# Edge-attribute products of a graph layer moved to the early stages and kept in memory

**Profile.** How to read it: one execution, slowest core, us unless ns; L and a number is a source line. 1 busy time by engine, 2 the same in 40 slices (tenths; PEclk the granted TensorE clock), 3 DMA queues, 4 the chain that set the end, 5 groups by cost and what they waited for, 6 DMA issues and landing times. The chain is left out here.

```text
span 2559.1 us, 35898 instructions
## 1 busy us (share of the span) xinstructions
PE 1938.4 (76%) x7586; PEld 1153.6 (45%) x7599; DVE 1392.4 (54%) x3308; ACT 793.2 (31%) x1894; POOL 925.0 (36%) x939
## 2 busy tenths in 40 slices
PE   5580069689499699994849999999997598545593
PEld 2230023245254344443428888888885354323251
DVE  5765467556200365881247777777775473221465
ACT  0210024300211100551137777777775000201000
POOL 0188055075000274640014444444442000057470
PEclk9795589889699899997979999999999799755797
DMA  1110456265490274753044444444441560110471
GB/s 52 56 44 7 100 174 181 55 192 163 160 351 1 92 224 135 207 148 132 0 146 130 141 142 142 141 141 141 142 138 66 198 224 1 33 25 7 125 205 52
DMA packets 158746, 308.14 MB, mean 120 GB/s; under 512 B 52201, under 2 KB 70136, under 8 KB 158037
## 3 DMA queue, kind: packets, MB, share of 16 engines
q0 software_dynamic: 65392, 195.72, 25.9%
q1 hardware_dynamic: 89836, 107.81, 13.1%
q10 hardware_dynamic: 3449, 3.81, 0.5%
HBM read 245.58 MB, written 61.60 MB: 120 GB/s over the span
## 5 line engine op out<-in xcount | busy, mean ns | idle before, releaser
L740 POOL DMA_INDIRECT gb<-d_ts,srcI x168 | 161.4, 961 | 347.4 <-ACTq L1220 253.1
L1035 PE MATMUL psum<-gb,oh 128*128 128x512 f32 x504 | 281.5, 649 | 0.0
L1552 ACT ACTIVATE units<-psum,bkvc,gkvc 128x128 f32<-128x128 f32 x632 | 229.5, 473 | 1.0 <-PE psum L1510 0.8
L740 POOL DMA_INDIRECT sg<-d_tes,srcI x84 | 79.5, 946 | 318.0 <-POOLq L222 292.7
L1012 DVE TENSOR_TENSOR gb<-gb,wt 128x512 f32<-128x512 f32 x252 | 172.5, 685 | 0.2 <-issue 0.2
L1457 POOL DMA_INDIRECT d_lgd<-lg,oslot x79 | 79.6, 1008 | 257.0 <-DVE lg L1608 252.4
L1324 PE MATMUL psum<-msgs,marks 128*128 128x512 f32 x336 | 169.1, 628 | 3.5 <-DVE msgs L1285 2.5
L1010 DVE TENSOR_SCALAR oh<-lane,dloc 128x128 f32<-128x128 f32 x252 | 73.9, 293 | 154.2 <-PE psum L1035 99.8
L1453 POOL DMA_INDIRECT gkv<-d_tkv,osrc x79 | 76.9, 973 | 217.7 <-POOLq L1395 185.9
L1032 PEld LDWEIGHTS psum<-wt,oh 128*128 128x128 f32 x504 | 93.4, 195 | 115.7 <-issue 114.7
L1241 ACT ACTIVATE msgs<-t,srt 128x128 f32<-128x128 f32 x252 | 78.2, 388 | 202.5 <-DVE t L1269 191.7
(11 more groups left out here) (324 smaller groups left out, 4300.8 us busy)
## 6 DMA issues: line engine op xcount, KB each, us to landing
d_vd<-zeros SPq DMA_DIRECT2D x7, 3072.0 KB, 24.2
gb<-d_vd SPq DMA_DIRECT2D x21, 1024.0 KB, 5.5
W<-in_L_gnn_W SPq DMA_DIRECT2D x2, 4096.0 KB, 19.5
spread<-d_dlocd SPq DMA_DIRECT2D x6, 896.0 KB, 6.0
h3r<-d_h3d SPq DMA_DIRECT2D x84, 64.0 KB, 3.4
ea<-in_edge_attr SPq DMA_DIRECT2D x78, 64.0 KB, 1.8
Wqkv<-in_L_gnn_Wqkv SPq DMA_DIRECT2D x1, 3072.0 KB
d_h3d<-h SPq DMA_DIRECT2D x21, 128.0 KB, 2.3
```

The lines of the kernel that those rows point to most:

```text
L740: g.indirect_dma_start(buf[:, t % ring, :], None, table[:, :], bass.IndirectOffsetOnAxis(ap=index[:, t:t + 1], axis=0)).then_inc(got[t % r ...
L1035: pe.matmul(e.acc[:, bass.ds(blk * D, D)], e.oh[:, u, :], e.gb2[:, u, :], start=False, stop=True, skip_group_check=True).then_inc(used, 1)
L1552: i = a.activation(e.units[:, (4 * k + c) * P:(4 * k + c + 1) * P], e.ps[3 + k][:, c * P:(c + 1) * P], ACT.Relu, scale=e.gkvc[:, 4 * k + c ...
```

**Timings so far.**

| what | value |
|---|---|
| time, median of 3 | 2558.46 us (2556.69 to 2561.3) |
| the profiled execution | 2560.84 us, span 2559.1 us |
| TensorE matmul busy, whole span | 1938.4 us (76%) |
| VectorE, ScalarE, GpSimd busy | 1392.4, 793.2, 925.0 us |
| edge stage: six first-weight products (L1500 to L1502), mean of one | 395 to 405 ns |
| edge stage: low half of the attributes on VectorE (L1598) x79 | 22.4 us |
| DMA traffic | 308.14 MB, mean 120 GB/s |

**Task.**

```python
def _mlp(x, W1, b1, g, be, W2, b2):
    hdn = x @ W1 + b1
    hdn = _ln(hdn) * g + be
    hdn = jax.nn.relu(hdn)
    return hdn @ W2 + b2
...
kv_in = jnp.concatenate([h[src], edge_feat], axis=-1)      # 512 + 128 columns
k = _mlp(kv_in, hk_W1, hk_b1, hk_g, hk_be, hk_W2, hk_b2).reshape(-1, NH, HEAD)
v = _mlp(kv_in, hv_W1, hv_b1, hv_g, hv_be, hv_W2, hv_b2).reshape(-1, NH, HEAD)
q = _mlp(h, hq_W1, hq_b1, hq_g, hq_be, hq_W2, hq_b2).reshape(-1, NH, HEAD)
logits = jnp.sum(q[dst] * k, axis=-1) / np.float32(np.sqrt(HEAD))
```

**Change tried.** A new class computes, for each tile of edges, the product of its attributes with both networks' attribute weights in plain float32, and stores 128 x 1024 values to a table in memory. Tiles 0 to 39 are done in `scatter_records` behind the queries, keys and values; tiles 40 to 78 in `load_sorted`. The edge stage loads the stored tile and adds the gathered node part to it. Some buffers of the early stages share memory with others to make room.

```diff
@@ -19,6 +19,8 @@
 EP, EC = 125, 80
 NT = EDGES // P + 1 + NB
 ET = -(-EDGES // P)
+EK = 2
+EFIRST = 40
 U = 4
 NI = NT // U
 IS = 6
...
@@ -459,7 +461,74 @@
             sp.wait_ge(self.stored[k], 16 * len(range(k, 2 * NB, self.SLOTS)))
 
 
-def scatter_records(e, nodes):
+class EdgeProducts:
+
+
+    OUT = 3
+
+    def __init__(self, e):
+        self.e = e
+        self.turned, self.copied, self.summed, self.taken = (
+            e.sem(f"ew_{f}") for f in ("turned", "copied", "summed", "taken"))
+        self.stored = [e.sem(f"ew_stored{k}") for k in range(self.OUT)]
+
+    def turn(self, pe, t):
+        e = self.e
+        if t >= 2:
+            pe.wait_ge(self.copied, t - 1)
+        pe.transpose(e.ps[4 + t % 2][:, 0:P], e.eaAll[:, t % EFIRST, :], e.ident[:, :]).then_inc(self.turned, 1)
+
+    def tensor(self, pe, first, last):
+        e = self.e
+        pe.wait_ge(e.eaAll_in, 16 if last < ET else 16 * 3)
+        pe.wait_ge(e.eaW1_in, 16 * EK)
+        self.turn(pe, first)
+        for t in range(first, last):
+            if t + 1 < last:
+                self.turn(pe, t + 1)
+            pe.wait_ge(self.copied, t + 1)
+            for k in range(EK):
+                g = EK * t + k
+                if g >= 2:
+                    pe.wait_ge(self.taken, g - 1)
+                pe.matmul(e.ps[6 + g % 2][:, :], e.eaT[:, t % 2, :], e.eaW1[:, k * D:(k + 1) * D], start=True,
+                          stop=True).then_inc(self.summed, 1)
+
+    def scalar(self, a, first, last):
+        e = self.e
+
+        def copy(t):
+            a.wait_ge(self.turned, t + 1)
+            if t >= 2:
+                a.wait_ge(self.summed, EK * (t - 1))
+            a.activation(e.eaT[:, t % 2, :], e.ps[4 + t % 2][:, 0:P], ACT.Copy).then_inc(self.copied, 1)
+
+        copy(first)
+        for t in range(first, last):
+            if t + 1 < last:
+                copy(t + 1)
+            for k in range(EK):
+                g = EK * t + k
+                a.wait_ge(self.summed, g + 1)
+                if k == 0 and t >= self.OUT:
+                    a.wait_ge(self.stored[t % self.OUT], 16 * (t // self.OUT))
+                a.activation(e.ewout[:, t % self.OUT, k * D:(k + 1) * D], e.ps[6 + g % 2][:, :],
+                             ACT.Copy).then_inc(self.taken, 1)
+
+    def sync(self, sp, first, last):
+        e = self.e
+        for t in range(first, last):
+            sp.wait_ge(self.taken, EK * (t + 1))
+            sp.dma_start(e.eaw[t * P:(t + 1) * P, :], e.ewout[:, t % self.OUT, :]).then_inc(self.stored[t % self.OUT], 16)
+        if last < ET:
+            sp.wait_ge(self.turned, last)
+            for tile, src in e.attribute_rest:
+                sp.dma_start(tile, src).then_inc(e.eaAll_in, 16)
+        for k in range(self.OUT):
+            sp.wait_ge(self.stored[k], 16 * len(range(k, last, self.OUT)))
+
+
+def scatter_records(e, nodes, products):
 
 
     nc = e.nc
...
@@ -477,14 +546,18 @@
         @block.tensor
         def _(pe):
             nodes.tensor(pe)
+            pe.wait_ge(nodes.taken, 3 * NB)
+            products.tensor(pe, 0, EFIRST)
 
         @block.scalar
         def _(a):
             nodes.scalar(a)
+            products.scalar(a, 0, EFIRST)
 
         @block.sync
         def _(sp):
             nodes.sync(sp)
+            products.sync(sp, 0, EFIRST)
 
         @block.vector
         def _(v):
...
@@ -560,6 +633,7 @@
             a.wait_ge(across, 1)
             for k, tile in enumerate((e.osrc, e.odst, e.oslot)):
                 a.activation(tile[:, :], e.ps[3][:, k * ET:(k + 1) * ET], ACT.Copy).then_inc(ordered, 1)
+            products.scalar(a, EFIRST, ET)
             a.wait_ge(ordered, 3)
 
         @block.sync
...
@@ -579,6 +653,7 @@
                 if c >= 2:
                     sp.wait_ge(read, c - 1)
                 sp.dma_start(e.spread[:, c % 2, :], flat[:, c * C:(c + 1) * C].to_broadcast([P, C])).then_inc(back[c % 2], 16)
+            products.sync(sp, EFIRST, ET)
 
         @block.tensor
         def _(pe):
...
@@ -595,6 +670,7 @@
             for k in range(3):
                 i = pe.transpose(e.ps[3][:, k * ET:(k + 1) * ET], e.ordF[:, k, :], e.ident[0:ET, 0:ET])
             i.then_inc(across, 1)
+            products.tensor(pe, EFIRST, ET)
 
         @block.vector
         def _(v):
...
@@ -1416,10 +1492,9 @@
     got = [e.landed() for k in range(2)]
     egot = e.landed()
     vst, lst = e.landed(), e.landed()
-    (ta, eac, eal, m1, added, st, vare, sdr, norm, xnr, tx, rl, high, low, m2k, m2v, vo, lgr) = (
-        e.sem(f"{name}_{f}") for f in ("ta", "eac", "eal", "m1", "added", "steps", "vare", "sd", "norm", "xn", "tx",
+    (added, st, vare, sdr, norm, xnr, tx, rl, high, low, m2k, m2v, vo, lgr) = (
+        e.sem(f"{name}_{f}") for f in ("added", "steps", "vare", "sd", "norm", "xn", "tx",
                                        "relu", "high", "low", "m2k", "m2v", "vout", "logits"))
-    M1 = e.psum[:, 512:1536]
     LN = 5
     PR = 3
 
...
@@ -1481,27 +1556,12 @@
         @block.sync
         def _(sp):
             for t in range(ET):
-                n = min(P, EDGES - t * P)
                 if t >= U:
-                    sp.wait_ge(ta, t + 1 - U)
-                sp.dma_start(e.ea[0:n, t % U, :], e.attributes[t * P:t * P + n, :]).then_inc(egot[t % U], 16)
+                    sp.wait_ge(added, t + 1 - U)
+                sp.dma_start(e.ew[:, t % U, :], e.eaw[t * P:(t + 1) * P, :]).then_inc(egot[t % U], 16)
 
         @block.tensor
         def _(pe):
-            def attributes(t):
-
-                hold(pe, (egot[t.u], t.turn * 16 + 16), (eal, t.n))
-                pe.transpose(e.ps[0][:, t.u * P:(t.u + 1) * P], e.ea[:, t.u, :], e.ident[:, :]).then_inc(ta, 1)
-
-            def first(t):
-
-                hold(pe, (eal, t.n + 1), (added, t.n))
-                for ps, wh, wl in ((e.ps[1], e.kW1h, e.kW1l), (e.ps[2], e.vW1h, e.vW1l)):
-                    pe.matmul(ps[:, :], e.eaTh[:, t.u, :], wh[:, :], start=True, stop=False)
-                    pe.matmul(ps[:, :], e.eaTh[:, t.u, :], wl[:, :], start=False, stop=False)
-                    i = pe.matmul(ps[:, :], e.eaTl[:, t.u, :], wh[:, :], start=False, stop=True)
-                i.then_inc(m1, 1)
-
             def hidden(t):
                 for k in range(2):
 
...
@@ -1525,14 +1585,10 @@
             def values(t):
                 second(t, 1, e.ps[6], e.vW2h, e.vW2l, (vo, t.n), m2v)
 
-            steps(pe, [(1, hidden), (4, attributes), (0, keys), (3, first), (0, values)])
+            steps(pe, [(1, hidden), (0, keys), (0, values)])
 
         @block.scalar
         def _(a):
-            def turned_in(t):
-                hold(a, (ta, t.n + 1))
-                a.activation(e.eaTh[:, t.u, :], e.ps[0][:, t.u * P:(t.u + 1) * P], ACT.Copy).then_inc(eac, 1)
-
             def root(t):
                 hold(a, (vare, t.n + 1))
                 a.activation(e.sd2[:, t.r, :], e.va2[:, t.r, :], ACT.Sqrt).then_inc(sdr, 1)
...
@@ -1561,16 +1617,16 @@
                 hold(a, (m2v, t.n + 1), (vst[t.u], t.turn * 16))
                 a.activation(e.vout[:, t.u, :], e.ps[6][:, :], ACT.Copy).then_inc(vo, 1)
 
-            steps(a, [(1, units), (4, turned_in), (2, root), (2, normalize), (0, value_out)])
+            steps(a, [(1, units), (2, root), (2, normalize), (0, value_out)])
 
         @block.vector
         def _(v):
             def statistics(t):
                 at = t.n * LN
 
-                hold(v, (m1, t.n + 1), (got[0][t.u], t.turn * 16 + 16), (tx, 2 * t.n - 2))
+                hold(v, (egot[t.u], t.turn * 16 + 16), (got[0][t.u], t.turn * 16 + 16), (tx, 2 * t.n - 2))
                 hid = e.hid[:, t.r, :]
-                v.tensor_tensor(hid, M1, e.gkv[:, t.u, :], ALU.add).then_inc(added, 1)
+                v.tensor_tensor(hid, e.ew[:, t.u, :], e.gkv[:, t.u, :], ALU.add).then_inc(added, 1)
                 hold(v, (added, t.n + 1))
                 for k in range(2):
                     v.bn_stats(e.st2[:, t.r, k, :], hid[:, k * D:(k + 1) * D]).then_inc(st, 1)
...
@@ -1593,11 +1649,6 @@
                     v.tensor_tensor(e.hTl[:, t.r, k * D:(k + 1) * D], e.units[:, k * D:(k + 1) * D],
                                     e.hTh[:, t.r, k * D:(k + 1) * D], ALU.subtract).then_inc(low, 1)
 
-            def attributes_lower(t):
-                hold(v, (eac, t.n + 1))
-                v.tensor_tensor(e.eaTl[:, t.u, :], e.ps[0][:, t.u * P:(t.u + 1) * P], e.eaTh[:, t.u, :],
-                                ALU.subtract).then_inc(eal, 1)
-
             def product(t):
 
                 hold(v, (m2k, t.n + 1), (got[1][t.u], t.turn * 16 + 16), (lst[t.u], t.turn * 16))
...
@@ -1607,7 +1658,7 @@
                 hold(v, (lgr, t.n * PR + 2))
                 v.tensor_tensor(e.lg[:, t.u, 0:H], e.lg[:, t.u, 0:H], e.qg[:, t.u, D:D + H], ALU.add).then_inc(lgr, 1)
 
-            steps(v, [(2, statistics), (2, scales), (1, lower), (4, attributes_lower), (0, product)])
```

(55 more changed lines are left out.)

**Estimate beforehand.** TensorE was taken to pace the edge stage at 8.0 us a tile, VectorE next at 7.1; 2558 us less 75 gained plus 83 paid in the early stages made 2566 us, range 2525 to 2600.

**Outcome.** Change in run time: +1.8%.

The kernel takes 2604.82 us (median of 4, 2603.99 to 2612.2) against 2559.0 us: ratio 1.0185, 95% interval 1.0165 to 1.0206. The forecast was 2566 us, range 2525 to 2600.

What follows compares the result with a forecast made beforehand.

Steps and rivals of the forecast that it cites:

- Which way it goes: Whole kernel: slower by over 0.2% at chance 0.50, faster by over 0.2% at 0.38, within 0.2% at 0.12.
- What the edge stage gains: Third layer's edge stage: pace falls from 8.0 to 7.1 us a tile, VectorE next limit; 75 us gained after fill.
- The start: Load block ahead of the scatter stage: the prediction's sum had no term for it.
- The first 40 tiles: Scatter stage: 84 us of products on TensorE, free from about 184 us, GpSimd working to 262; 6 us stick out.
- The sorted records' load behind the remaining attributes: Sorted-load stage: the records' load queues behind the remaining attributes and costs another 6 us.
- The second 39 tiles: Sorted-load stage: stores issued after the last spread load; beyond three buffered tiles 36 x 2.1 = 76 us, less 5 overlap.
- The way to the other side: Edge stage runs at TensorE's floor of 6.6 us a tile, saves 111 us; kernel takes 2534 us; no separate chance.

**Why the prediction was wrong.**

The main cause of the measured outcome: the early stages grew by more than the edge stage of the third layer shrank. With the products, their stores and the attribute loads left out and the edge stage kept in its new form, the kernel took 2518.3 us, 43 us less than the kernel before; with them it takes 2604.8 us. So 87 us are paid early for 43 us gained.

- **Which way it goes: right.** The forecast was slower, 83 us paid and 75 us gained, 2566 us. The direction holds; the time, 2604.8 us, lies outside the range of 2525 to 2600 us. By the starts in the trace 93 us were paid and 44 us gained, and 5 us came back in a stretch between, unexplained.
- **What the edge stage gains: the step that failed most.** The prediction had VectorE as the next limit, at 7.1 us a tile in place of 8.0, and 75 us gained with the fill. The limit was named rightly: TensorE fell from full to 364 of 400 us busy, waiting 35 us for VectorE's logits; with VectorE's addition of epsilon moved to ScalarE the stage became 20.7 us shorter; with 39 MB of its loads left out it stayed at 580.7 us. But the pace is 7.4 us, and the gain 44 us. The forecast left VectorE 5.9 us of work and 1.2 us of idle time a tile; it has 6.1 and 1.3. Its idle time fell from 1.79 to 1.31 us a tile (400 us windows: 400 - 310.7 over 50 tiles, 400 - 329.1 over 54), nearly all of it at the reciprocal, where the wait went from 0.86 to 0.43 us. The wait at the first addition was to shrink with the products and did not: 12.7 us for 50 tiles before, 12.9 us for 54 after. Before the change 9.8 of the 12.7 us were put down to the transposes of the hidden tile, which the change keeps, and none to the products. And VectorE's work fell by 0.12 us and not by 0.28, mostly because the addition of epsilon went from 174 to 288 ns; what slows it stays open.
- **The start: missed.** The sum had nothing ahead of the scatter stage (`scatter_records`). The load block ahead of it grew by 15 us, as the sync engine took 13.7 us for one issue behind the attributes' 2.6 MB. With those loads issued one stage later the first normalization was back at 91.7 us and the next stages began 15 us earlier; the kernel took 2590.6 us, in a session in which the kernel before took 2550.6 us.
- **The first 40 tiles: hidden, as argued.** 6 us were to stick out of the scatter stage. GpSimd's last record and the last product copy start at 275.8 and 277.4 us, so at most 1 to 2 us did.
- **The sorted records' load behind the remaining attributes: right in size, for another reason.** 6 us were forecast for a load queued behind others, and the delay grew from 15.5 to 21.4 us. But the sync engine was busy issuing the remaining attributes for 8.05 us before it came to the records' load; once issued, the load landed after 12.7 us, against 12.0 us before.
- **The second 39 tiles: right in size, partly by luck.** 71 us were forecast beyond the old end of the stage, as 36 tiles of 2.1 us less 5 us of overlap; 73 came (93.1 - 20.0). The order of the sync engine was read rightly: ScalarE stood 24.8 us in front of a buffer whose store was issued only behind the last spread load, and with the stores on GpSimd the next stage began 15 us earlier. But the 36 tiles took 69.4 us, 1.93 us each; nothing overlapped, as the first of them was copied right at the end of the last comparison; and the stage's end grew by 3.4 us (13.3 us from the last copy to the next stage, against 9.9 us from the last comparison). The pace was put between ScalarE's copies and the stores, and it is neither: TensorE was full, and in bfloat16, with half as many matmul records per product, the second stage's stores ran at 389 GB/s and the next stage began 25 us earlier.
- **The way to the other side: a slip in the sum.** With 111 us saved, the prediction's own terms (2558 - 111 + 83) make 2530 us and not 2534. It did not come: the edge stage ran at 7.4 and not at 6.6 us a tile.

The Trainium skill has under "FP8 and Floating Point Precision", section "TensorE Precision Notes", that true float32 takes four passes through the array. The trace does not count passes, but it fits: the edge stage had made each such product in three matmuls of halves, and both products and the transpose cost there, by an estimate from its own pace (7 of 39 matmuls of 8.0 us), about 1.4 us a tile; the early stages spend 1.85 us of TensorE on the same tile. The work moved off the limiting engine grew on the way, and half of it was put where nothing hid it.

**What to carry to other kernels.**

In this kernel, work moved into an idle stretch was free only as far as that stretch reached and the queue of issues was open, so compare the moved work's length with the time left to the stage's end, and the place of its stores in the program order of their engine. Loads prefetched inside a block still lengthened it by their issue time, 15 us here. When the limiting engine is relieved, take the next one's idle time apart (round trips to other engines, gaps behind its own results) and keep every part that no removed operation caused.

**What the runs showed that was not expected.**

GpSimd's store of the logits takes 1.69 us in the mean where it took 1.01 us. With 39 MB of loads left out it is still 1.70 us, and without the addition of epsilon too. In the two instances below it starts just as VectorE adds the hidden tile; what changed is that the addition's first operand came from PSUM and now comes from SBUF. VectorE's and GpSimd's timeline before the change:

```profile
1507.61 1.23 DVE L1573 TENSOR_TENSOR hid<-psum,gkv 128x1024 f32<-128x1024 f32 x1 [0.17 <-PE psum L1510]
...
1507.72 1.01 POOL L1457 DMA_INDIRECT d_lgd<-lg,oslot  x1 [3.32 <-DVE lg L1608]
```

and after it:

```profile
1500.95 1.23 DVE L1629 TENSOR_TENSOR hid<-ew,gkv 128x1024 f32<-128x1024 f32 x1 [0.20 <-issue]
...
1501.03 2.03 POOL L1532 DMA_INDIRECT d_lgd<-lg,oslot  x1 [1.11 <-DVE lg L1659]
```

The store lasts 0.88 us beyond the end of the addition, nearly its undisturbed length, as if it had been held until then. The Trainium skill's page "GPSIMD Engine Reference", section "Specifications", names this: GpSimd shares its SBUF interfaces with VectorE, and contends with instructions that have two SBUF inputs. The trace agrees, 2.03 against 1.01 us in these two instances, though no run put the operand back into PSUM. GpSimd works 4.9 us of each 7.4 and is not the limit, so no cost of it is seen. The addition of epsilon on VectorE rose from 169 to 295 ns in the median in the same change; what holds it up was not tried.

TensorE's granted clock was 0.54 from 210 to 250 us with bfloat16 products (28.4 of 40 us busy) and 1.00 with float32 ones (40 of 40 us busy): in the shorter form the early tiles ran near the lower of the two levels, 1.2 GHz. From 345 to 385 us of the same kernel it was 0.93, near the upper level of 2.4 GHz, with 27.8 of 40 us busy.
